# Decoder layer on one NeuronCore: maximum and subtraction of the attention scores over two sequences at a time

## The chip, the cores and the metric

The kernel runs on one NeuronCore of a Trainium2 chip. The metric is the device time of one execution in microseconds (us); lower is better. TensorE, VectorE, ScalarE, GpSimd and the DMA queues of that core run side by side and wait for each other through semaphores only.

## The reference, cut to what matters

One decoder layer over 32 sequences of 128 tokens and 128 features: a gated recurrent block, cross attention to a context, and a mixture of eight experts, each followed by a residual sum and a layer norm. The change touches the cross attention alone, whose softmax runs over the eight heads (axis 1), not over the keys:

```python
q = proj_split(Q, W_Q)          # [b, h=8, s=128, dh=16]
k = proj_split(K, W_K)
v = proj_split(V, W_V)
scores = jnp.einsum('bhqd,bhkd->bhqk', q, k) / jnp.sqrt(jnp.float32(dh))
attn = jax.nn.softmax(scores, axis=1)      # over the heads
ctx = jnp.einsum('bhqk,bhkd->bhqd', attn, v)
```

For each sequence the scores are 128 keys (partitions) by 8 heads by 128 queries, so the softmax needs, for every key and query, the maximum over 8 heads, eight differences, eight exponentials, a sum over the heads and a division.

## The kernel before, in words

The work is written for each engine by hand, in program order; an engine runs its list strictly in that order and each instruction waits on semaphores. The 32 sequences form eight groups (u = 0 to 7) of four sequences (j = 0 to 3). A software pipeline goes through units a = -2 to 6; in unit a each engine works on the layer norm after the recurrent block of group a+2, on the scores of group a+1, on the softmax and context of group a, and on the routing of groups a-1 and a-2. After the units come the last attention steps and 39 expert tiles, whose weights are loaded from HBM by the SyncE queue.

The scores of a sequence go through these steps:

- TensorE, `scores(u, k)` (L428): the scores of two sequences, j = 2k and 2k+1, into the four PSUM banks `pair`. There is one such buffer, so `scores(u, 1)` waits until both subtractions of `scores(u, 0)` are done (semaphore `shifted`).
- VectorE, `maximum(u, j)` (L939): the maximum over the heads from PSUM into `mx`, one sequence of 128x1024 numbers at a time; a `link` makes VectorE wait for its end. `shift(u, j)` (L945) then writes scores minus maximum into `E[:, j]`. `E` has one place for each j, so it waits until TensorE has used up the weights of the same j of the group before (`ctx_ready`).
- ScalarE, `exps(u, j)` (L661): exponential in place, 128x1024.
- TensorE, `head_sum(u, j)` (L442): the sum over the heads into the one bank `SM`; it waits for `exps(u, j)` and, as that bank has no second copy, for the reciprocal of the sequence before (`recip_ready`).
- VectorE, `inverse(u, j)` (L955): the reciprocal `re`. GpSimd, `normalize(u, j)` (L1261): `E` times `re`. TensorE, `context(u, j)` (L455): the weighted values.

In unit a TensorE's list reads: `context(a-1, 3)`, `queries(a+1)` (L403), `head_sum(a, 1)`, `project`, `mix`, `context(a, 0)`, `head_sum(a, 2)`, `scores(a+1, 0)`, `context(a, 1)`, `positions` (L502 to L507), `head_sum(a, 3)`, `values` (L412), `context(a, 2)`, `head_sum(a+1, 0)`, `turn_x2`, `scores(a+1, 1)`, `route_logits`, `turn_x1`. So between the end of the first pair of scores of group a+1 and the sum that needs the first exponential of that group there stand five short pieces of TensorE work. VectorE's list of unit a is:

```python
inverse(a, 1); ln2(a - 1); best_rank(a - 2); ln1(a + 2); inverse(a, 2)
maximum(a + 1, 0); own_positions(a - 2); shift(a + 1, 0); count(a - 2)
inverse(a, 3); maximum(a + 1, 1); shift(a + 1, 1); gate_score(a - 2)
inverse(a + 1, 0); maximum(a + 1, 2); best_logit(a - 1)
maximum(a + 1, 3); shift(a + 1, 2); shift(a + 1, 3)
```

GpSimd's list of unit a ends with `normalize(a, 2)`, `ln1_power`, `places`, `normalize(a, 3)`, two scatters of routed rows (L1331), `normalize(a+1, 0)`, two scatters, `normalize(a+1, 1)`. After the last unit VectorE builds the first table of expert tiles (L1084 on), for which the loads of expert weights wait.

Of the kernel before, what the change touches and what calls it, by code (L numbers as in the profile page):

```python
# [22 lines left out]
ALU = mybir.AluOpType  # L23
ACT = mybir.ActivationFunctionType
AX = mybir.AxisListType
# [5 lines left out]
P = 128  # L31
NSEQ = 32
UB = 4
UN = NSEQ // UB
UT = UB * P
H, DH = 8, 16
# [26 lines left out]
def at_least(eng, sem, n):  # L63

    if isinstance(n, int) and n <= 0:
        return
    eng.wait_ge(sem, n)
# [24 lines left out]
def decoder_program(nc, x_t, x_tok, ctx_t, wz_t, wx_t, wx_rows, wdt_t, small, a_log, wout_t, wqkvo_t,  # L92
                    wred_t, wg, w1b, w2, consts, out):
    ctx = ExitStack()
    with ctx:
        def sb(name, shape, dt=F32):
            return ctx.enter_context(nc.sbuf_tensor(name, shape, dt))
# [9 lines left out]
        pair = ps[:, 0:RG, :].rearrange("p g (v k q) -> p (g v) k q", v=HV, k=2)  # L107
# [42 lines left out]
        mx = sb("mx", [P, 2, P]); E = sb("E", [P, 4, H, P])  # L150
# [56 lines left out]
        def rows_turned():  # L207

            return ps[:, 2, 0:P]
# [16 lines left out]
        def real(u):  # L226

            return 0 <= u < UN
# [94 lines left out]
        def _(pe):  # L323
# [92 lines left out]
            def scores(u, k):  # L416

                if real(u):
                    if k == 0:
                        pe.wait_ge(S["qbd_ready"], u + 1)  # L420
                    if u == 0:
                        pe.wait_ge(S["k_copied"], 1)
                        pe.wait_ge(S["z_gated"], UN - 1)
                    at_least(pe, S["shifted"], UB * u + 2 * k)
                    for j in (2 * k, 2 * k + 1):
                        for g in range(RG):
                            rows = slice(g * HV * DH, (g + 1) * HV * DH)
                            last = mm(pair[:, g * HV:(g + 1) * HV, j % 2, :], kt[rows, u, j * P:(j + 1) * P],  # L428
                                      qbd[rows, u % NB, :, j, :], start=True, stop=True, tile_position=(g * HV * DH, 0))
                    last.then_inc(S["scores"], 1)  # L430
# [87 lines left out]
            def turn_rows(t):  # L518

                if t < NT:  # L520
                    if t == 0:
                        pe.wait_ge(S["shifted"], UB * UN)
                    pe.wait_ge(rows_in[t % NI], 16 * (t // NI + 1))
                    at_least(pe, S["rowT_copied"], t)
                    tr(rows_turned(), xr[:, t % NR, 0:P], ident).then_inc(S["rowT"], 1)  # L525

            def hidden(t):

                if t < NT:
                    pe.wait_ge(w1_in[t % NX], 16 * (t // NX + 1))  # L530
                    if t < 2:
                        pe.wait_ge(S["shifted"], UB * UN)
                    at_least(pe, S["gelu"], t - 1)
                    pe.wait_ge(S["rowT_copied"], t + 1)
                    for c in range(FC):
                        last = mm(ps[:, t % 2, c * P:(c + 1) * P], w1t[:, t % NX, c * P:(c + 1) * P],  # L536
                                  xrT[:, t % NQ, :], start=True, stop=True)
                    last.then_inc(S["hidden"], 1)
# [89 lines left out]
        def _(act):  # L628
            A = nc.scalar.activation
            link = Chain(act, S["act"])  # L630
# [26 lines left out]
            def exps(u, j):  # L657

                if real(u):
                    act.wait_ge(S["shifted"], UB * u + j + 1)  # L660
                    A(E[:, j, :, :], E[:, j, :, :], ACT.Exp).then_inc(S["exp_ready"], 1)  # L661

            def variance_x1(u):
# [175 lines left out]
        def _(dve):  # L839
            V = nc.vector  # L840
            link = Chain(dve, S["dve"])
# [58 lines left out]
            def router():  # L900

                dve.wait_ge(S["router_pow"], 1)
                link(V.tensor_scalar(g8[:, 18:19], g8[:, 17:18], 1e-4, None, ALU.max))
                link(V.reciprocal(g8[:, 18:19], g8[:, 18:19]))
                V.tensor_scalar(g8[:, 0:16], wgs[:, :], g8[:, 18:19], None, ALU.mult).then_inc(S["router_norm"], 1)
# [7 lines left out]
            def router_kept():  # L913

                dve.wait_ge(S["wg_turned"], 1)
                V.tensor_copy(wgT[:, :], W2[0:16, 0:NE]).then_inc(S["wgT_ready"], 1)
                dve.wait_ge(S["router_mm"], 1)
                link(V.tensor_copy(wr[:, :], W2[:, 16:16 + NE]))

                V.tensor_copy(pr[:, 0, :], wr[:, :]).then_inc(S["wr_kept"], 1)  # L920
# [11 lines left out]
            lg = W2[:, 0:UB * NE].rearrange("p (t e) -> p t e", t=UB)  # L932
            pos = W0[:, 0:UB * NE].rearrange("p (t e) -> p t e", t=UB)

            def maximum(u, j):

                if real(u):
                    dve.wait_ge(S["scores"], 2 * u + j // 2 + 1)
                    link(V.tensor_reduce(mx[:, j % 2, :], pair[:, :, j % 2, :].rearrange("p h q -> p q h"), AX.X, ALU.max))  # L939

            def shift(u, j):

                if real(u):
                    at_least(dve, S["ctx_ready"], UB * u + j - 3)
                    V.tensor_tensor(E[:, j, :, :], pair[:, :, j % 2, :],  # L945
                                    mx[:, j % 2, :].unsqueeze(1).to_broadcast([P, H, P]),
                                    ALU.subtract).then_inc(S["shifted"], 1)

            def inverse(u, j):

                if real(u):
                    i = UB * u + j
                    dve.wait_ge(S["summed"], i + 1)
                    at_least(dve, S["attn_ready"], i - 1)
                    V.reciprocal(re[:, j % 2, :], SM).then_inc(S["recip_ready"], 1)  # L955
# [10 lines left out]
            def early_gate(u):  # L966

                dve.wait_ge(S["yd_ready"], 1)
                dve.wait_ge(S["z_gated"], u + 1)
                for c in range(2):  # L970
                    last = V.tensor_tensor(sz[:, u, c, :].rearrange("p (b l) -> p b l", b=UB),  # L971
                                           sz[:, u, c, :].rearrange("p (b l) -> p b l", b=UB),
                                           yd[:, c, :].unsqueeze(1).to_broadcast([P, UB, P]), ALU.mult)
                last.then_inc(S["g_ready"], 1)

            def ln1(u):

                if real(u):
                    dve.wait_ge(S["mixed"], u + 1)
                    dve.wait_ge(xk_in[u % 2], 16 * (u // 2 + 1))  # L980
                    at_least(dve, S["x1_ready"], u)
                    V.tensor_tensor(xs[:, :, :], W0.rearrange("p (b d) -> p b d", b=UB),
                                    xk[:, u % 2, :].rearrange("p (b d) -> p b d", b=UB),
                                    ALU.add).then_inc(S["ln1_sum"], 1)
                    dve.wait_ge(S["ln1_sum"], u + 1)
                    layer_norm(xs, st, mv, nm, S["ln1_var"])

            def ln2(u):

                if real(u):  # L990
                    dve.wait_ge(S["proj"], u + 1)
                    at_least(dve, S["x2_ready"], u)
                    dve.wait_ge(S["x1_kept"], u + 1)
                    V.tensor_tensor(xs2[:, :, :], W2.rearrange("p (b d) -> p b d", b=UB),
                                    x1r[:, u % 2, :, :], ALU.add).then_inc(S["ln2_sum"], 1)
                    dve.wait_ge(S["ln2_sum"], u + 1)
                    layer_norm(xs2, st2, mv2, nm2, S["ln2_var"])
# [10 lines left out]
            def best_rank(u):  # L1008

                if real(u):  # L1010
                    dve.wait_ge(S["ranked"], u + 1)
                    V.tensor_reduce(r4[:, 1, :], rk[:, :, :], AX.X, ALU.max).then_inc(S["best"], 1)
# [116 lines left out]
            def unit(a):  # L1129
                if a == -2:  # L1130
                    early_gate(0)
                    early_gate(1)
                    router()
                inverse(a, 1)
                ln2(a - 1)
                best_rank(a - 2)
                ln1(a + 2)
                if a == -2:
                    router_kept()
                    position_tables()  # L1140
                inverse(a, 2)
                maximum(a + 1, 0)
                own_positions(a - 2)
                shift(a + 1, 0)
                count(a - 2)
                inverse(a, 3)
                maximum(a + 1, 1)
                shift(a + 1, 1)
                gate_score(a - 2)
                inverse(a + 1, 0)  # L1150
                maximum(a + 1, 2)
                best_logit(a - 1)
                maximum(a + 1, 3)
                shift(a + 1, 2)
                shift(a + 1, 3)

            for a in range(-2, UN - 1):
                unit(a)
# [290 lines left out]
```

## Time and profile before

| | us |
|---|---|
| median of 3 runs | 305.99 |
| lowest and highest of them | 304.39, 307.66 |
| the profiled execution's own time | 308.94 |
| its span, first to last instruction | 307.1 |
| TensorE busy with matmuls in the span | 263.4 (86%) |
| VectorE busy | 236.0 (77%) |
| GpSimd busy | 200.2 (65%) |
| ScalarE busy | 180.1 (59%) |

The profiled execution lasted 308.94 us, of which 1.84 us lie outside the span. The attention units fill roughly the stretch from 38 to 190 us, and the expert tiles the stretch from 190 to 290 us.

### The profile page before, as it was taken

To read this page: it belongs to the slowest core of one execution; us is meant where nothing else is said; L and a number is where in the kernel's file an instruction comes from. 1 tells how busy PE (TensorE), PEld (TensorE's weight loads), DVE (VectorE), ACT (ScalarE), POOL (GpSimd) and SP (SyncE) were. 2 spreads that over 40 slices of the span, in tenths; PEclk is the share of its full clock that TensorE was granted. 3 is DMA by queue.
4 is the path that set the end of the run, shared out by engine and by line. 5 is a ranking of instruction groups with operands and counts; after the bars stand their busy time and mean duration, and the time that the engine had idled before them with its cause. 6 is when DMAs were issued, how large, how long until landed. Compare 5 with 4: busy or idle time off the path is not lost.

```text
span 307.1 us, 7640 instructions
## 1 busy us (share of the span) xinstructions
PE 263.4 (86%) x2452; PEld 222.1 (72%) x2452; DVE 236.0 (77%) x693; ACT 180.1 (59%) x448; POOL 200.2 (65%) x206
## 2 busy tenths in 40 slices
PE   3999769999999999999999977859975999999700
PEld 3444547878888788887887866759874999899600
DVE  4994088899899999999999986446786587768930
ACT  4654468284566746667456533438556588799810
POOL 4305945756848798997989887554477573365770
PEclk9999799999999999999999997979999799999955
DMA  5981020020201802010000011746438877887100
GB/s 151 357 318 35 2 68 0 3 70 0 70 3 26 334 22 79 26 34 24 17 11 28 2 35 40 210 145 175 131 113 222 230 213 203 270 251 226 37 23 0
DMA packets 19894, 32.30 MB, mean 105 GB/s; under 512 B 3758, under 2 KB 9218, under 8 KB 19728
## 3 DMA queue, kind: packets, MB, share of 16 engines
q1 hardware_dynamic: 16832, 26.87, 29.6%
q0 software_dynamic: 2656, 4.84, 4.5%
q8 instruction: 21, 0.34, 0.4%
q10 hardware_dynamic: 368, 0.11, 0.2%
q14 instruction: 17, 0.14, 0.2%
HBM read 26.97 MB, written 5.28 MB: 105 GB/s over the span
## 4 chain that ended last, share of the span: by engine, by line
PE 61%; DVE 11%; issue 6%; POOL 6%; ACT 6%; DMA 4%; SPq 3%; POOLq 0%; ACTq 0%
PE ps L442 17%; PE ps L536 7%; PE ps L553 7%; PE ps L428 5%; PE ps L379 5%; PE ps L347 5%; PE ps L455 4%; DMA late<-in_w1b 3%; PE ps L403 3%; POOL E L1261 2%; PE ps L487 2%; POOL expert_lists L1331 2%; PE ps L356 2%; DVE E L945 2%; PE ps L467 1%
## 5 line engine op out<-in xcount | busy, mean ns | idle before, releaser
L1261 POOL TENSOR_TENSOR E<-E,re 128x1024 f32<-128x1024 f32 x31 | 73.3, 2365 | 20.1 <-DVE re L955 19.9
L442 PE MATMUL ps<-E,cst 128*128 128x128 f32 x512 | 66.7, 284 | 6.3 <-DVE re L955 3.9
L442 PEld LDWEIGHTS ps<-E,cst 128*128 128x128 f32 x512 | 60.8, 195 | 14.7 <-ACT E L661 8.3
L1361 POOL DMA_INDIRECT out<-ot,xr x39 | 38.5, 986 | 26.5 <-ACT ot L810 19.8
L536 PE MATMUL ps<-xrT,late 128*128 128x128 f32 x312 | 43.5, 284 | 4.7 <-DMA late<-in_w1b 4.2
L553 PE MATMUL ps<-sz,late 128*128 x312 | 43.5, 284 | 4.5 <-DVE rsd L1174 2.1
L800 ACT ACTIVATE late<-ps,late 128x128 f32<-128x128 f32 x156 | 44.7, 386 | 0.0
L536 PEld LDWEIGHTS ps<-xrT,late 128*128 128x128 f32 x312 | 39.6, 199 | 5.7 <-DMA late<-in_w1b 4.8
L553 PEld LDWEIGHTS ps<-sz,late 128*128 128x128 f32 x312 | 39.1, 197 | 5.7 <-issue 5.6
L1331 POOL DMA_INDIRECT expert_lists<-x,idx x32 | 32.0, 1000 | 16.5 <-DVE x L1039 8.2
L939 DVE TENSOR_REDUCE mx<-ps 128x128 f32<-128x1024 f32 x32 | 38.6, 1206 | 3.9 <-PE ps L428 2.8
L661 ACT ACTIVATE E<-E 128x1024 f32<-128x1024 f32 x32 | 33.7, 1053 | 12.0 <-DVE E L945 11.8
L945 DVE TENSOR_TENSOR E<-ps,mx 128x1024 f32<-128x1024 f32 x32 | 38.4, 1220 | 0.7
L955 DVE RECIPROCAL re<-ps 128x128 f32<-128x128 f32 x32 | 30.5, 952 | 6.2 <-PE ps L442 6.0
L792 ACT ACTIVATE xrT<-ps 128x128 f32<-128x128 f32 x39 | 11.1, 284 | 26.5 <-PE ps L525 26.2
L1165 DVE SCALAR_TENSOR_TENSOR xb<-late,xr 128x128 f32<-128x128 f32 x39 | 13.7, 351 | 15.5 <-PE ps L536 15.4
L1271 POOL TENSOR_TENSOR sz<-sz,yd 128x512 f32<-128x512 f32 x12 | 14.8, 1267 | 11.2 <-DVE sz L971 11.2
L455 PE MATMUL ps<-E,vbd 128*32 128x128 f32 x512 | 20.9, 282 | 0.6 <-POOL E L1261 0.6
L810 ACT ACTIVATE ot<-rsd,nb,rs 128x128 f32<-128x128 f32 x39 | 18.1, 521 | 4.7 <-DVE nb L1198 4.7
L428 PE MATMUL ps<-qbd,kt 32*128 32x256 f32 x256 | 18.3, 400 | 0.0
L347 PE MATMUL ps<-E,wz 128*128 128x512 f32 x32 | 17.5, 672 | 0.9 <-DMA E<-in_x_t 0.9
L379 PEld LDWEIGHTS ps<-wout,sz 128*128 128x128 f32 x128 | 15.8, 199 | 1.5 <-issue 1.5
(189 smaller groups left out, 431.9 us busy)
## 6 DMA issues: line engine op xcount, KB each, us to landing
late<-in_w1b SPq DMA_DIRECT2D x39, 322.0 KB
xr<-expert_lists SPq DMA_DIRECT2D x39, 65.0 KB, 3.2
E<-in_x_t SPq DMA_DIRECT2D x8, 256.0 KB, 6.4
qbd<-in_ctx_t SPq DMA_DIRECT2D x8, 256.0 KB, 6.5
xk<-in_x_tok SPq DMA_DIRECT2D x8, 256.0 KB, 3.3
ct_in<-in_ctx_t SPq DMA_DIRECT2D x8, 256.0 KB, 3.0
sz<-in_w SPq DMA_DIRECT2D x1, 2048.0 KB, 9.8
out<-ot,xr POOLq DMA_INDIRECT x39, 3.7
```

The source lines that it names most:

```text
L428: last = mm(pair[:, g * HV:(g + 1) * HV, j % 2, :], kt[rows, u, j * P:(j + 1) * P], qbd[rows, u % NB, :, j, :], start=True, stop=True, til ...
L442: last = mm(SM, ident, E[:, j, h, :], start=(h == 0), stop=(h == H - 1))
L455: last = mm(CT[pair * 2 * DH:(pair + 1) * 2 * DH, j * P:(j + 1) * P], vbd[:, u % 2, j, at:at + 2 * DH], E[:, j, 2 * pair + odd, :], start= ...
L536: last = mm(ps[:, t % 2, c * P:(c + 1) * P], w1t[:, t % NX, c * P:(c + 1) * P], xrT[:, t % NQ, :], start=True, stop=True)
L553: last = mm(ps[:, y_bank(t), 0:P], hT[:, t % GT, c * P:(c + 1) * P], w2s[:, bass.ds(e * FF + c * P, P)], start=(c == 0), stop=(c == FC - 1))
L661: A(E[:, j, :, :], E[:, j, :, :], ACT.Exp).then_inc(S["exp_ready"], 1)
L800: last = A(hT[:, t % GT, c * P:(c + 1) * P], ps[:, t % 2, c * P:(c + 1) * P], ACT.Gelu, bias=w1t[:, t % NX, FF + c:FF + c + 1])
L939: link(V.tensor_reduce(mx[:, j % 2, :], pair[:, :, j % 2, :].rearrange("p h q -> p q h"), AX.X, ALU.max))
L945: V.tensor_tensor(E[:, j, :, :], pair[:, :, j % 2, :], mx[:, j % 2, :].unsqueeze(1).to_broadcast([P, H, P]), ALU.subtract).then_inc(S["shi ...
L1261: G.tensor_tensor(E[:, j, :, :], E[:, j, :, :], re[:, j % 2, :].unsqueeze(1).to_broadcast([P, H, P]), ALU.mult).then_inc(S["attn_ready"], 1)
L1331: G.indirect_dma_start(out=lists, out_offset=bass.IndirectOffsetOnAxis(ap=idx[:, u % 2, t:t + 1], axis=0), in_=x2[:, u % 2, t, :], in_offs ...
L1361: G.indirect_dma_start(out=out, out_offset=bass.IndirectOffsetOnAxis(ap=xr[:, t % NR, P + 1:ROW].bitcast(U32), axis=0), in_=ot[:, t % NO, ...
```

## The change

VectorE's maximum and subtraction now take both sequences of a pair in one instruction each: the maximum reads 128x2048 numbers and writes 128x256, the subtraction writes 128x2048 numbers. The counts of the semaphore `shifted` go from four to two for each group, and in all waits on it with them. In VectorE's unit the second maximum and subtraction of the first pair move ahead of `count` and `inverse(a, 3)`, and the first pair's subtraction waits for `context(a, 1)` in place of `context(a, 0)`; the second pair's waits for `context(a, 3)` as a whole, where half of it waited for `context(a, 2)`.

```diff
@@ -421,7 +421,7 @@
                     if u == 0:
                         pe.wait_ge(S["k_copied"], 1)
                         pe.wait_ge(S["z_gated"], UN - 1)
-                    at_least(pe, S["shifted"], UB * u + 2 * k)
+                    at_least(pe, S["shifted"], 2 * u + k)
                     for j in (2 * k, 2 * k + 1):
                         for g in range(RG):
                             rows = slice(g * HV * DH, (g + 1) * HV * DH)
@@ -519,7 +519,7 @@
 
                 if t < NT:
                     if t == 0:
-                        pe.wait_ge(S["shifted"], UB * UN)
+                        pe.wait_ge(S["shifted"], 2 * UN)
                     pe.wait_ge(rows_in[t % NI], 16 * (t // NI + 1))
                     at_least(pe, S["rowT_copied"], t)
                     tr(rows_turned(), xr[:, t % NR, 0:P], ident).then_inc(S["rowT"], 1)
@@ -529,7 +529,7 @@
                 if t < NT:
                     pe.wait_ge(w1_in[t % NX], 16 * (t // NX + 1))
                     if t < 2:
-                        pe.wait_ge(S["shifted"], UB * UN)
+                        pe.wait_ge(S["shifted"], 2 * UN)
                     at_least(pe, S["gelu"], t - 1)
                     pe.wait_ge(S["rowT_copied"], t + 1)
                     for c in range(FC):
@@ -657,7 +657,7 @@
             def exps(u, j):
 
                 if real(u):
-                    act.wait_ge(S["shifted"], UB * u + j + 1)
+                    act.wait_ge(S["shifted"], 2 * u + j // 2 + 1)
                     A(E[:, j, :, :], E[:, j, :, :], ACT.Exp).then_inc(S["exp_ready"], 1)
 
             def variance_x1(u):
@@ -932,18 +932,18 @@
             lg = W2[:, 0:UB * NE].rearrange("p (t e) -> p t e", t=UB)
             pos = W0[:, 0:UB * NE].rearrange("p (t e) -> p t e", t=UB)
 
-            def maximum(u, j):
-
-                if real(u):
-                    dve.wait_ge(S["scores"], 2 * u + j // 2 + 1)
-                    link(V.tensor_reduce(mx[:, j % 2, :], pair[:, :, j % 2, :].rearrange("p h q -> p q h"), AX.X, ALU.max))
-
-            def shift(u, j):
-
-                if real(u):
-                    at_least(dve, S["ctx_ready"], UB * u + j - 3)
-                    V.tensor_tensor(E[:, j, :, :], pair[:, :, j % 2, :],
-                                    mx[:, j % 2, :].unsqueeze(1).to_broadcast([P, H, P]),
+            def maximum(u, k):
+
+                if real(u):
+                    dve.wait_ge(S["scores"], 2 * u + k + 1)
+                    link(V.tensor_reduce(mx[:, :, :], pair.rearrange("p h k q -> p k q h"), AX.X, ALU.max))
+
+            def shift(u, k):
+
+                if real(u):
+                    at_least(dve, S["ctx_ready"], UB * (u - 1) + 2 * k + 2)
+                    V.tensor_tensor(E[:, 2 * k:2 * k + 2, :, :], pair.rearrange("p h k q -> p k h q"),
+                                    mx[:, :, :].unsqueeze(2).to_broadcast([P, 2, H, P]),
                                     ALU.subtract).then_inc(S["shifted"], 1)
 
             def inverse(u, j):
@@ -1144,15 +1144,11 @@
                 shift(a + 1, 0)
                 count(a - 2)
                 inverse(a, 3)
-                maximum(a + 1, 1)
-                shift(a + 1, 1)
                 gate_score(a - 2)
                 inverse(a + 1, 0)
-                maximum(a + 1, 2)
+                maximum(a + 1, 1)
                 best_logit(a - 1)
-                maximum(a + 1, 3)
-                shift(a + 1, 2)
-                shift(a + 1, 3)
+                shift(a + 1, 1)
 
             for a in range(-2, UN - 1):
                 unit(a)
```

VectorE, a unit in the middle of the attention: from `inverse(a, 2)` (the first L955) over the first pair of scores (L939 maximum, L945 subtraction) and `inverse(a, 3)` (the second L955) to `gate_score` (L1033, L1039). Before:

```order
L955 RECIPROCAL re<-ps 128x128
L939 TENSOR_REDUCE mx<-ps 128x128
L1025 TENSOR_TENSOR pr<-ps,oh 128x32
L1026 TENSOR_REDUCE r<-pr 128x4
L945 TENSOR_TENSOR E<-ps,mx 128x1024
L1018 TENSOR_REDUCE cu<-oh 128x8
L955 RECIPROCAL re<-ps 128x128
L939 TENSOR_REDUCE mx<-ps 128x128
L945 TENSOR_TENSOR E<-ps,mx 128x1024
L1033 TENSOR_REDUCE r<-er 128x4
L1039 RECIPROCAL x<-r 128x4
```

The same place now:

```order
L955 RECIPROCAL re<-ps 128x128
L939 TENSOR_REDUCE mx<-ps 128x256
L1025 TENSOR_TENSOR pr<-ps,oh 128x32
L1026 TENSOR_REDUCE r<-pr 128x4
L945 TENSOR_TENSOR E<-ps,mx 128x2048
L1018 TENSOR_REDUCE cu<-oh 128x8
L955 RECIPROCAL re<-ps 128x128
L1033 TENSOR_REDUCE r<-er 128x4
L1039 RECIPROCAL x<-r 128x4
```

The second sequence's maximum and subtraction have moved up into the first's, ahead of `inverse(a, 3)`; two instructions are gone.

VectorE, the end of the last unit: the second pair of scores of group 7, `best_logit` (L1003 to L1006) between, and the first instruction of the table (L1084). Before:

```order
L939 TENSOR_REDUCE mx<-ps 128x128
L1003 TENSOR_REDUCE r<-ps 128x4
L1005 TENSOR_TENSOR least<-ps,r 128x32
L1006 TENSOR_TENSOR df<-ps,r 128x32
L939 TENSOR_REDUCE mx<-ps 128x128
L945 TENSOR_TENSOR E<-ps,mx 128x1024 x2
L1084 COPY cn<-ps 1x8
```

The same place now:

```order
L939 TENSOR_REDUCE mx<-ps 128x256
L1003 TENSOR_REDUCE r<-ps 128x4
L1005 TENSOR_TENSOR least<-ps,r 128x32
L1006 TENSOR_TENSOR df<-ps,r 128x32
L945 TENSOR_TENSOR E<-ps,mx 128x2048
L1084 COPY cn<-ps 1x8
```

Both maxima of the pair now stand ahead of `best_logit`, and one subtraction behind it does the work of two. The lists of TensorE, ScalarE and GpSimd are unchanged.

## Rows read from the trace of the kernel before

**Rows 1.** The chain that ended last, shares of the span by engine.

```profile
PE 61%; DVE 11%; issue 6%; POOL 6%; ACT 6%; DMA 4%; SPq 3%; POOLq 0%; ACTq 0%
```

**Rows 2.** Stretches: us, busy PE, PEld, DVE, ACT, POOL, granted clock, DMA share, GB/s.

```profile
92.00:111.00 19.00, 18.89 (x217) 15.98 (x216) 18.02 (x42) 11.59 (x24) 15.71 (x16) 1.00 0.43 155
...
186.00:190.00 4.00, 3.97 (x32) 3.67 (x32) 2.52 (x12) 1.36 (x3) 3.85 (x4) 0.57 0.07 17
```

**Rows 3.** TensorE in order of time, unit 5: start, us, engine, line, operation.

```profile
150.51 1.15 PE L428 MATMUL ps<-qbd,kt 32*128 32x256 f32 x16
...
152.33 2.03 PE L442 MATMUL ps<-E,cst 128*128 128x128 f32 x16
154.20 1.06 PE L412 MATMUL ps<-wqkvo,ct_in 128*128 128x128 f32 x8
155.18 0.64 PE L455 MATMUL ps<-E,vbd 128*32 128x128 f32 x16
155.76 2.05 PE L442 MATMUL ps<-E,cst 128*128 128x128 f32 x16
...
158.18 1.15 PE L428 MATMUL ps<-qbd,kt 32*128 32x256 f32 x16
...
160.73 0.64 PE L455 MATMUL ps<-E,vbd 128*32 128x128 f32 x16
```

**Rows 4.** VectorE in order of time, the same unit.

```profile
148.50 0.68 DVE L982 TENSOR_TENSOR xs<-ps,xk 128x512 f32<-128x512 f32 x1
...
151.73 1.23 DVE L939 TENSOR_REDUCE mx<-ps 128x128 f32<-128x1024 f32 x1
152.99 0.19 DVE L1025 TENSOR_TENSOR pr<-ps,oh 128x32 f32<-128x32 f32 x1
153.21 0.19 DVE L1026 TENSOR_REDUCE r<-pr 128x4 f32<-128x32 f32 x1
153.31 1.22 DVE L945 TENSOR_TENSOR E<-ps,mx 128x1024 f32<-128x1024 f32 x1
...
154.56 0.95 DVE L955 RECIPROCAL re<-ps 128x128 f32<-128x128 f32 x1
...
159.39 1.22 DVE L939 TENSOR_REDUCE mx<-ps 128x128 f32<-128x1024 f32 x1 [0.38 <-PE ps L428]
```

**Rows 5.** ScalarE, the same unit: the exponential of the first sequence.

```profile
154.56 1.06 ACT L661 ACTIVATE E<-E 128x1024 f32<-128x1024 f32 x1 [1.19 <-DVE E L945]
```

**Rows 6.** GpSimd, the same unit: `normalize(5, 3)` and the first scatter behind it.

```profile
155.59 2.36 POOL L1261 TENSOR_TENSOR E<-E,re 128x1024 f32<-128x1024 f32 x1
...
158.95 1.10 POOL L1331 DMA_INDIRECT expert_lists<-x,idx  x1 [0.99 <-DVE x L1039]
```

**Rows 7.** Group 1: VectorE's first maximum, and TensorE's sum that needs its exponential.

```profile
57.66 1.22 DVE L939 TENSOR_REDUCE mx<-ps 128x128 f32<-128x1024 f32 x1
...
61.54 2.05 PE L442 MATMUL ps<-E,cst 128*128 128x128 f32 x16
```

**Rows 8.** Group 0: the same two places.

```profile
39.84 1.22 DVE L939 TENSOR_REDUCE mx<-ps 128x128 f32<-128x1024 f32 x1
...
44.77 2.05 PE L442 MATMUL ps<-E,cst 128*128 128x128 f32 x16 [2.41 <-ACT E L661]
```

**Rows 9.** Group 7: the same two places, and its last two subtractions.

```profile
169.08 1.23 DVE L939 TENSOR_REDUCE mx<-ps 128x128 f32<-128x1024 f32 x1
...
173.57 2.05 PE L442 MATMUL ps<-E,cst 128*128 128x128 f32 x16
...
180.14 2.35 DVE L945 TENSOR_TENSOR E<-ps,mx 128x1024 f32<-128x1024 f32 x2
```

**Rows 10.** TensorE after waits: `queries` slow and at speed, and a slow `head_sum`.

```profile
33.23 2.07 PE L403 MATMUL ps<-x1T,wqkvo 128*128 128x512 f32 x2 [1.21 <-ACT x1T L699]
...
161.49 1.13 PE L403 MATMUL ps<-x1T,wqkvo 128*128 128x512 f32 x2
...
186.03 3.34 PE L442 MATMUL ps<-E,cst 128*128 128x128 f32 x16 [3.87 <-DVE re L955]
```

## The prediction, made before the changed kernel had run

> **What bounds the kernel now.** I read the chain of waits first. TensorE holds 61% of it and VectorE 11% [rows 1]. Then I read the stretches. In a unit in the middle of the attention TensorE works 18.89 of 19.00 us at the full clock, while VectorE works 18.02 [rows 2]. So TensorE sets the pace of the units, and VectorE has about 1 us to spare in each. Spare time on average says nothing of when a result is due, so the third view is the order of time around the changed place.
>
> The reader is to see a short loop there. TensorE ends `scores(6, 0)` and goes on with five pieces that need nothing of it: `context`, `positions`, `head_sum(5, 3)`, `values`, `context`. The sum `head_sum(6, 0)` at 155.76 us is the first to need the new exponential [rows 3]. Meanwhile VectorE takes the maximum at 151.73, two small instructions of `own_positions`, and the subtraction at 153.31 [rows 4]; ScalarE's exponential starts at 154.56 and ends at 154.56 + 1.06 = 155.62 [rows 5]. TensorE starts 0.14 us after that. The trip over VectorE and ScalarE (151.73 to 155.62, 3.89 us) is just hidden behind TensorE's five pieces, with 0.14 us of cover left. That 0.14 us is what the change has to pay from.
>
> **The change part by part.** *Size of the new instructions.* No row shows them. For the maximum, 128x32 numbers take 0.19 us and 128x1024 take 1.23 [rows 4], so a number more in each partition costs 1.04 / 992 = 1.05 ns, and 2048 take 1.23 + 1.07 = 2.30 us. For the subtraction, 128x512 take 0.68 us and 128x1024 take 1.22 [rows 4], which is 1.05 ns again and 2.30 us. From above, a pair costs no more than two single ones and the gap between them, 2.49 us for the maximum and 2.44 for the subtraction. From below, if the fixed part fell away altogether, 2 x (1.23 - 0.19) = 2.08 and, at 1.05 ns a number, 2.15. I take 2.30 for both, the value nearest to the rows. What VectorE saves for a pair is then 2.49 - 2.30 = 0.19 on the maxima and 2.35 - 2.30 = 0.05 on the subtractions [rows 9], 0.24 us in all, 16 times: 3.8 us of VectorE's time. As TensorE sets the pace, I count it at nothing, except in the last unit.
>
> *The first pair of scores, where the change costs.* The first exponential now waits for both sequences. From 151.73 the maximum ends at 154.03; `own_positions` takes the 0.35 us that lay between maximum and subtraction before; the subtraction goes from 154.38 to 156.68; the exponential starts 0.03 later as before, and ends at 156.71 + 1.06 = 157.77. `head_sum(6, 0)` could have started at 155.76, so TensorE waits 2.0 us. Nothing stands ahead of it in TensorE's strict order that could fill this. With the bounds above, the wait is 2.0 - 0.4 to 2.0 + 0.3 us.
>
> *What is queued behind it.* `inverse(5, 3)` stood at 154.56 [rows 4], ahead of the second maximum; now it follows the double subtraction and `count`, at about 156.8, and ends at 157.75. `head_sum(6, 0)` also waits for it, as the bank of sums has no copy: a second wait that ends within 0.02 us of the first. Were the exponential faster, the reciprocal would hold TensorE at the same point. Behind it `normalize(5, 3)` on GpSimd goes from 155.59 to 157.8 [rows 6] and ends at 160.2; TensorE wants its result for `context(5, 3)` at 160.73 + 2.0 = 162.7 [rows 3], so 2.5 us of cover remain. The scatter behind it on GpSimd's queue goes from 158.95 to about 160.3 [rows 6], less than the unit has moved by then. No DMA changes its place.
>
> *The second pair.* It starts when `scores(6, 1)` ends, at 158.18 + 1.15 + 2.0 = 161.3; the maximum ends at 163.7. Its subtraction now waits for `context(5, 3)` as a whole, which ends at 162.7 + 0.6 = 163.3 and so comes first. This new wait costs nothing; what hides it is the maximum itself, and without that it would be 0.6 us. The next user, `head_sum(6, 2)`, comes units of work later.
>
> *So every unit becomes longer by its wait.* TensorE has only 0.11 us of idle time in 19.00 to give back [rows 2], and later units wait in the same way. Groups 2 to 6 (five, of which rows 3 to 5 show the last): 5 x 2.0 = 10.0. Group 1 has no `own_positions`: 57.66 + 2.30 + 0.03 + 2.30 + 0.03 + 1.06 = 63.4 against 61.54 [rows 7], 1.8. Group 0, where TensorE has already waited 2.41 us: 39.84 + 4.66 + 1.06 = 45.56 against 44.77 [rows 8], 0.8. Group 7: 169.08 + 6.04 = 175.12 against 173.57 [rows 9], 1.55; from there to the last sums TensorE waits for VectorE (3.87 us at 186.03 [rows 10]), so the second pair's saving of 0.24 counts, leaving 1.3. Sum 13.9 us.
>
> *The clock.* After the wait of 3.87 us `head_sum` took 3.34 us in place of 2.05 [rows 10]; the granted clock of 186 to 190 us is 0.57, near 1.2 of 2.4 GHz [rows 2]. After the 2.41 us of group 0 it took 2.05, the full clock [rows 8]. In group 0 the wait grows to 2.41 + 0.8 = 3.2 us, between these; I count the slow sum there, 1.3 us. The waits of 2.0 us lie under the 2.41 that cost nothing, and I count none for them.
>
> *Sum.* 13.9 + 1.3 = 15.2 us. The table of expert tiles and all that follows wait for the end of the units, so the expert part moves as a whole. The profiled execution becomes 308.94 + 15.2 = 324.1 us. It lay 2.95 us above the median of the runs shown; on the median the forecast is 305.99 + 15.2 = 321.2 us. With both bounds of the new instructions in all eight groups (-3.2 and +2.4) and with or without the slow sum, the forecast's own range is 316.7 to 323.6.
>
> **The rivals.** *VectorE sets the pace (faster).* For it: VectorE is busy 18.02 of 19.00 us and has 11% of the chain. If the first exponential were covered in spite of its 2 us, the 3.8 us saved on VectorE would come out at the end: 302.2 us. It decides from the point where TensorE has 2.0 us more of other work ahead of `head_sum(a+1, 0)`. Against it: the order of TensorE is unchanged, and 0.14 us is all the cover there is. The Trainium skill has both sides in "Perfetto Trace Analysis", "Optimizing Scalar/DVE Operations": grouping into larger operations improves throughput where the engine is saturated, and where Scalar or Vector are not saturated but cause bubbles on other engines, breaking instructions up may let work complete sooner. By its first half the time would be 302.2, by its second half the change goes the wrong way; the rows put this place under the second.
>
> *The clock falls in every unit (slower still).* If each wait of 2 us also left TensorE at the lower clock for the sum behind it, groups 1 to 7 would pay 7 x 1.3 = 9.1 us more: 330.3 us. For it: `queries` at 33.23 took 2.07 us in place of 1.13 after a wait of only 1.21 [rows 10]. Against it: the 2.41 us of group 0. The Trainium skill, "TensorE: Matmul & The Clock Gate", "What's actually happening", says that the slow clock is the default and activity releases it; by that rule a longer wait in each unit makes this rival likelier, and the 0.57 of rows 2 agrees with it.
>
> **How the numbers follow.** The forecast gets 0.77, the clock in every unit 0.15, VectorE's pace 0.05, and 0.03 is left for a mixture in which most of the wait is found again elsewhere. A measurement here tells about 1% from no change (the three runs spread by 0.5% to either side). VectorE's 302.2 is 1.2% below, so I split its 0.05 into 0.03 faster and 0.02 same; 0.01 of the mixture is within 1% too; the rest is slower, 0.94. The range goes from the forecast's lower end to the clock's time: 316.5 to 330.5.
>
> **What would show it right or wrong.** Right: VectorE's maximum and subtraction at 2.2 to 2.4 us each; before each `head_sum(a+1, 0)` TensorE idle for 1.6 to 2.3 us, released by ScalarE's exponential or VectorE's reciprocal; units of about 21 us in place of 19; the stretches behind the units as long as before, only later. Wrong: double instructions much shorter or longer than that; no wait at that sum; granted clock near 0.5 after each wait; or a wait at `context(a, 3)` or at the second subtraction that I have put at nothing.

## The result, and the profile after

The changed kernel takes 327.48 us in the median (326.71 to 328.42), the kernel before 305.97 (304.39 to 307.66): a ratio of 1.070, 95% interval 1.064 to 1.077. It is 21.5 us slower. The prediction said 15.2 us slower, 321.2 us, with a stated range of 316.5 to 330.5. Its forecast's own range, worked out from its terms, was 316.7 to 323.6, and the result lies above that.

The chain that ended last, of the changed kernel, against [rows 1]:

```profile
PE 47%; DVE 25%; issue 7%; ACT 7%; DMA 5%; SPq 3%; POOL 2%; POOLq 0%; ACTq 0%; DVEq 0%
```

VectorE's share has gone from 11% to 25%, though it works less than before. The costliest groups have the two new instructions (line, engine, operation, count | busy us, mean ns | idle before):

```profile
L939 DVE TENSOR_REDUCE mx<-ps 128x256 f32<-128x2048 f32 x16 | 36.6, 2287 | 5.5 <-PE ps L428 4.6
...
L945 DVE TENSOR_TENSOR E<-ps,mx 128x2048 f32<-128x2048 f32 x16 | 36.5, 2284 | 0.2
```

Both take 2.29 and 2.28 us where 2.30 was forecast. A stretch of 21 us in the middle of the attention reads (us, busy PE, PEld, DVE, ACT, POOL, granted clock, DMA share, GB/s):

```profile
121.00:142.00 21.00, 18.30 (x210) 15.48 (x210) 17.13 (x31) 11.65 (x23) 16.15 (x17) 1.00 0.11 38
```

TensorE, which worked 18.89 of 19.00 us [rows 2], now stands still for 2.7 of 21. The same unit as in [rows 3], TensorE in order of time (start, us, and in brackets the idle time before and its releaser):

```profile
142.91 1.15 PE L428 MATMUL ps<-qbd,kt 32*128 32x256 f32 x16
...
147.01 1.13 PE L412 MATMUL ps<-wqkvo,ct_in 128*128 128x128 f32 x8 [0.25 <-DVE r L1026]
...
150.20 2.05 PE L442 MATMUL ps<-E,cst 128*128 128x128 f32 x16 [1.49 <-ACT E L661]
...
152.62 1.15 PE L428 MATMUL ps<-qbd,kt 32*128 32x256 f32 x16
...
156.78 1.10 PE L403 MATMUL ps<-x1T,wqkvo 128*128 128x512 f32 x2 [0.96 <-ACT x1T L699]
...
164.82 1.15 PE L428 MATMUL ps<-qbd,kt 32*128 32x256 f32 x16
```

There are three waits in it. From the first `scores` to the `head_sum` that needs the new exponential it is now 150.20 - 142.91 = 7.29 us; before it was 155.76 - 150.51 = 5.25 [rows 3]. The difference, 2.04, is the forecast wait; 0.25 of it falls earlier, ahead of `values`, which needs a bank that `own_positions` must read first. The wait of 0.96 ahead of `queries` (L403) was not forecast. The unit, from one first `scores` to the next, is 164.82 - 142.91 = 21.91 us long. Before, it took 150.51 - 131.38 = 19.13 us, from this row to the first of [rows 3]:

```profile
131.38 1.15 PE L428 MATMUL ps<-qbd,kt 32*128 32x256 f32 x16
```

`queries` of [rows 10] followed the second `scores` of [rows 3] by 161.49 - 158.18 = 3.31 us, and now follows by 156.78 - 152.62 = 4.16.

VectorE in the same unit:

```profile
144.12 2.29 DVE L939 TENSOR_REDUCE mx<-ps 128x256 f32<-128x2048 f32 x1
...
146.78 2.28 DVE L945 TENSOR_TENSOR E<-ps,mx 128x2048 f32<-128x2048 f32 x1
...
149.09 0.95 DVE L955 RECIPROCAL re<-ps 128x128 f32<-128x128 f32 x1
...
153.83 2.29 DVE L939 TENSOR_REDUCE mx<-ps 128x256 f32<-128x2048 f32 x1 [0.58 <-PE ps L428]
...
156.49 0.18 DVE L1006 TENSOR_TENSOR df<-ps,r 128x32 f32<-128x32 f32 x1
156.59 2.28 DVE L945 TENSOR_TENSOR E<-ps,mx 128x2048 f32<-128x2048 f32 x1
```

And ScalarE's two instructions that the waits name:

```profile
149.09 1.06 ACT L661 ACTIVATE E<-E 128x1024 f32<-128x1024 f32 x1 [3.83 <-DVE E L945]
...
155.28 0.60 ACT L699 ACTIVATE x1T<-ps 128x512 f32<-128x512 f32 x1 [1.89 <-PE ps L390]
```

The exponential ends at 149.09 + 1.06 = 150.15 and `head_sum` starts 0.05 us later. Ahead of `queries` the trace names the copy `x1T`, but that ended at 155.88, and TensorE started at 156.78. A releaser that had long been done is not the one. `queries(u)` has a further wait in the code, on `diff_ready`, which the last instruction of `best_logit` (L1006) raises, because the logits and the queries use the same PSUM bank (`W2` in the code); that instruction ends at 156.49 + 0.18 = 156.67, 0.11 us before `queries` starts. Before, it stood between two short maxima; now it stands behind one double maximum.

### The profile page after: what moved, and what is told of

Its sections match the earlier page's. It is cut to its first block, busy times and chain, and to the rows that moved or that the text cites. A ratio compares the mean times of both kernels' runs of the same rounds, so it can differ in the third digit from the quotient of the medians.

```text
span 325.0 us, 7593 instructions
## 1 busy us (share of the span) xinstructions
PE 266.1 (82%) x2452; PEld 224.0 (69%) x2452; DVE 233.1 (72%) x661; ACT 180.1 (55%) x448; POOL 200.1 (62%) x206
## 4 chain that ended last, share of the span: by engine, by line
PE 47%; DVE 25%; issue 7%; ACT 7%; DMA 5%; SPq 3%; POOL 2%; POOLq 0%; ACTq 0%; DVEq 0%
PE ps L442 14%; DVE mx L939 7%; DVE E L945 6%; PE ps L536 6%; PE ps L553 5%; PE ps L428 5%; DMA late<-in_w1b 4%; PE ps L347 4%; PE ps L379 3%; ACT E L661 3%; PE ps L403 3%; DVE re L955 2%; PE ps L487 2%; PE ps L356 2%; PE ps L467 1%
## 5 line engine op out<-in xcount | busy, mean ns | idle before, releaser
L442 PE MATMUL ps<-E,cst 128*128 128x128 f32 x512 | 69.2, 292 | 18.2 <-ACT E L661 14.3
L442 PEld LDWEIGHTS ps<-E,cst 128*128 128x128 f32 x512 | 64.2, 203 | 26.8 <-ACT E L661 17.6
L1357 POOL DMA_INDIRECT out<-ot,xr x39 | 38.4, 985 | 24.1 <-ACT ot L810 16.8
L955 DVE RECIPROCAL re<-ps 128x128 f32<-128x128 f32 x32 | 30.6, 955 | 29.8 <-PE ps L442 29.5
L536 PE MATMUL ps<-xrT,late 128*128 128x128 f32 x312 | 42.6, 281 | 3.4 <-DMA late<-in_w1b 1.8
L536 PEld LDWEIGHTS ps<-xrT,late 128*128 128x128 f32 x312 | 38.7, 195 | 5.0 <-DMA late<-in_w1b 4.0
L939 DVE TENSOR_REDUCE mx<-ps 128x256 f32<-128x2048 f32 x16 | 36.6, 2287 | 5.5 <-PE ps L428 4.6
L945 DVE TENSOR_TENSOR E<-ps,mx 128x2048 f32<-128x2048 f32 x16 | 36.5, 2284 | 0.2
L1161 DVE SCALAR_TENSOR_TENSOR xb<-late,xr 128x128 f32<-128x128 f32 x39 | 13.7, 350 | 13.4 <-PE ps L536 12.5
L428 PE MATMUL ps<-qbd,kt 32*128 32x256 f32 x256 | 19.3, 417 | 0.0
L455 PEld LDWEIGHTS ps<-E,vbd 128*32 128x32 f32 x512 | 12.0, 109 | 5.8 <-issue 3.5
```

The source lines that it names most:

```text
L442: last = mm(SM, ident, E[:, j, h, :], start=(h == 0), stop=(h == H - 1))
L455: last = mm(CT[pair * 2 * DH:(pair + 1) * 2 * DH, j * P:(j + 1) * P], vbd[:, u % 2, j, at:at + 2 * DH], E[:, j, 2 * pair + odd, :], start= ...
L939: link(V.tensor_reduce(mx[:, :, :], pair.rearrange("p h k q -> p k q h"), AX.X, ALU.max))
L945: V.tensor_tensor(E[:, 2 * k:2 * k + 2, :, :], pair.rearrange("p h k q -> p k h q"), mx[:, :, :].unsqueeze(2).to_broadcast([P, 2, H, P]), ...
L1357: G.indirect_dma_start(out=out, out_offset=bass.IndirectOffsetOnAxis(ap=xr[:, t % NR, P + 1:ROW].bitcast(U32), axis=0), in_=ot[:, t % NO, ...
```

## The experiments

Theory A: the change has two separate costs in a unit, the late first exponential (2.04 us) and the late `best_logit` (about 0.8 us). Theory B: the late `queries` are a consequence of the first, through ScalarE's list, as the releaser `x1T` suggests. In all but e3, e7 and e8 a pair of scores is put back to one sequence at a time, or the parts are mixed; the counts of `shifted` go with it and are left out of the diffs.

**e1, the second pair merged alone.**

```diff
-maximum(a + 1, 0); own_positions(a - 2); shift(a + 1, 0); count(a - 2); inverse(a, 3)
+maximum_one(a + 1, 0); own_positions(a - 2); shift_one(a + 1, 0); count(a - 2)
+inverse(a, 3); maximum_one(a + 1, 1); shift_one(a + 1, 1)
```

> The first pair of scores is taken one sequence at a time as before, the second pair in one instruction each as after the change (both maxima ahead of best_logit). Theory A, two separate costs in a unit: (1) the first exponential waits for both sequences, 2.04 us; (2) best_logit, moved behind the double maximum, holds the next queries on TensorE (both use the same PSUM bank), about 0.8 us in each of five units. Then (1) is gone and (2) stays: no wait of TensorE at the head_sum that follows values and context, queries start about 0.8 us later than before after the second scores, units of about 20 us, total 306 + 4 = 310 us (308 to 312). Theory B, the late queries are a consequence of (1), since the trace names the copy x1T on ScalarE, whose list is pushed back by the late exponential: then both are gone, 306 us (305 to 307).

312.0 us beside 303.73 of the kernel before on that chip, ratio 1.027 (1.015 to 1.039). TensorE over one unit:

```profile
134.85 1.15 PE L428 MATMUL ps<-qbd,kt 32*128 32x256 f32 x16
...
142.52 1.15 PE L428 MATMUL ps<-qbd,kt 32*128 32x256 f32 x16
...
146.67 1.10 PE L403 MATMUL ps<-x1T,wqkvo 128*128 128x512 f32 x2 [0.96 <-ACT x1T L699]
...
154.72 1.15 PE L428 MATMUL ps<-qbd,kt 32*128 32x256 f32 x16
```

There is no wait at the first exponential, and the whole 0.96 us ahead of `queries` is still there, with the exponential as early as before. Theory B falls. The unit takes 154.72 - 134.85 = 19.87 us, 0.74 more than before. Of the 8.3 us between the medians, five such units give 3.7 and two slow sums (places where `head_sum` and its neighbours run at the lower clock) in the profiled execution about 3.3; the rest is not assigned.

**e2, the first pair merged alone.**

```diff
-maximum(a + 1, 1); best_logit(a - 1); shift(a + 1, 1)
+maximum_one(a + 1, 2); best_logit(a - 1); maximum_one(a + 1, 3)
+shift_one(a + 1, 2); shift_one(a + 1, 3)
```

> The first pair in one instruction each, the second pair one sequence at a time with best_logit between its maxima as before. Theory A: the wait at the first exponential stays (TensorE 1.4 to 2.0 us idle ahead of head_sum), the late queries are gone: units of about 21.1 us, total 327.5 - 4.2 = 323.3 us (321 to 325). Theory B: the queries are as late as in the changed kernel, 327.5 us (326 to 329).

321.26 us beside the same 303.73, ratio 1.058 (1.049 to 1.068). TensorE over one unit:

```profile
139.71 1.15 PE L428 MATMUL ps<-qbd,kt 32*128 32x256 f32 x16
...
147.00 2.05 PE L442 MATMUL ps<-E,cst 128*128 128x128 f32 x16 [1.49 <-ACT E L661]
...
149.42 1.15 PE L428 MATMUL ps<-qbd,kt 32*128 32x256 f32 x16
...
160.90 1.15 PE L428 MATMUL ps<-qbd,kt 32*128 32x256 f32 x16
```

The wait at the first exponential is as long as in the changed kernel, and none is left ahead of `queries`. The unit takes 21.19 us, 2.06 more than before. The two costs add up: 0.74 + 2.06 = 2.80, and the changed kernel's unit is 21.91 - 19.13 = 2.78 longer.

**e3, the changed kernel with best_logit ahead of the second double maximum.**

```diff
-maximum(a + 1, 1); best_logit(a - 1); shift(a + 1, 1)
+best_logit(a - 1); maximum(a + 1, 1); shift(a + 1, 1)
```

> The changed kernel with one line moved: best_logit ahead of the second double maximum. Theory A: queries start again about 3.3 us after the second scores begin in place of 4.2, units of about 21.1 us in place of 21.9, total about 323.3 us (321 to 325). Theory B: no change, 327.5 us (326 to 329).

325.47 us, ratio 1.070 (1.059 to 1.081): nearly nothing was won, against the expectation. The wait ahead of `queries` is gone, as theory A has it, but units take 21.57 us and not 21.1. VectorE, from the end of one unit into the next (the first row and the last row are 11.0 us apart), and then TensorE:

```profile
133.04 0.19 DVE L1017 TENSOR_REDUCE r<-ps 128x4 f32<-128x32 f32 x1 [1.54 <-PE ps L487]
...
133.47 2.28 DVE L939 TENSOR_REDUCE mx<-ps 128x256 f32<-128x2048 f32 x1
...
144.00 2.23 DVE L939 TENSOR_REDUCE mx<-ps 128x256 f32<-128x2048 f32 x1
```

```profile
142.34 1.15 PE L428 MATMUL ps<-qbd,kt 32*128 32x256 f32 x16
...
146.82 1.13 PE L412 MATMUL ps<-wqkvo,ct_in 128*128 128x128 f32 x8 [0.57 <-DVE r L1040]
```

Now VectorE waits 1.54 us for the logits ahead of the maximum. From there on it runs without a pause into the next unit, where its next double maximum starts 144.00 - 142.34 = 1.66 us after the `scores` started; in the changed kernel that was 144.12 - 142.91 = 1.21. What `queries` won, the next first exponential gives back in part: the units of groups 2 to 5 are 1.8 us shorter in all than in the changed kernel. From the first `scores` of group 6 to the `head_sum` behind the table e3 loses 1.6 us again (205.10 - 163.91 = 41.19 us, against 206.12 - 164.82 = 41.30 with a slow sum of 1.7 in it); there `head_sum` has two waits that the changed kernel has not, 0.28 us at 166.15 and 0.58 at 182.70.

**e4, the second pair merged alone, with best_logit ahead of it.** The two edits of e1 and e3 together.

> First pair one sequence at a time, second pair in one instruction each with best_logit ahead of it: neither of the two costs is left, so theory A says units of 19.1 us and 306 us (304.5 to 307), with the 0.24 us that VectorE saves on a pair worth nothing where TensorE sets the pace. If VectorE's own time counted (the rival of the prediction), 8 x 0.24 = 1.9 us would come off: 304 us. Theory B: also 306 us.

307.46 us, ratio 1.012 (1.004 to 1.020), where no loss was expected. One row of VectorE and one of TensorE in the same unit:

```profile
140.27 0.19 DVE L1017 TENSOR_REDUCE r<-ps 128x4 f32<-128x32 f32 x1 [1.25 <-PE ps L487]
```

```profile
135.68 2.05 PE L442 MATMUL ps<-E,cst 128*128 128x128 f32 x16 [0.16 <-ACT E L661]
```

It is the same wait for the logits. Behind it VectorE's list runs without a pause over the next first pair of scores, whose maximum starts 1.67 us after the `scores` (149.57 to 151.24) in place of 1.22 [rows 3, rows 4]. So what VectorE has to do between the logits and the first exponential becomes the pace: units of 19.43 us and a wait of 0.16 us at the first exponential in each, from group 3 on. From the scores of group 1 to the `head_sum` behind the table the stretch is 2.0 us longer than before; the rest of the 3.7 us between the medians is not explained.

**e5 and e6, half of the merge, with the reciprocal early or late.** Both take the first pair's maximum in one instruction and its subtractions one by one; the second pair is taken one sequence at a time, as before the change. In e6 `inverse(a, 3)` stands behind both subtractions, as in the changed kernel.

```diff
 maximum(a + 1, 0); own_positions(a - 2); shift_one(a + 1, 0)
-count(a - 2); inverse(a, 3); shift_one(a + 1, 1)
+shift_one(a + 1, 1); count(a - 2); inverse(a, 3)
```

(e5 has the line with the minus, e6 the line with the plus.)

> First pair: the maximum over both sequences in one instruction, but the subtraction one sequence at a time, with count and inverse(a, 3) between the two subtractions as before; second pair as before the change. The first exponential then waits for one longer maximum only: 151.73 + 2.29 + 0.35 + 1.22 + 0.03 + 1.06 = 156.7 in the times of the kernel before, 0.9 us after head_sum could start, and the reciprocal of inverse(a, 3) ends at the same time. Theory A (the wait follows the length of what stands ahead of the first exponential): half the wait of e2, 0.9 to 1.0 us a unit, about 6 to 7 us over the kernel before, no late queries. A rival by which merging costs something of its own (a dearer instruction, another state of the memory) rather than by the delay of the first exponential: the same 2 us as e2, 14 to 17 us over the kernel before.

> As e5, but inverse(a, 3) stands behind both subtractions, as it does in the changed kernel. The first exponential is as early as in e5. If the reciprocal is a second wait of the same length, as the prediction has it (head_sum needs the bank of sums that inverse(a, 3) reads), TensorE waits 2.0 us a unit all the same, now released by VectorE's reciprocal and not by ScalarE: 14 to 17 us over the kernel before. If the exponential alone holds head_sum, it is as fast as e5: 6 to 7 us over the kernel before.

e5 takes 310.81 us, ratio 1.015 (1.009 to 1.020), and e6 318.23, ratio 1.040 (1.035 to 1.045), beside 306.26. TensorE over one unit of e5, then of e6:

```profile
133.11 1.15 PE L428 MATMUL ps<-qbd,kt 32*128 32x256 f32 x16
...
139.33 2.05 PE L442 MATMUL ps<-E,cst 128*128 128x128 f32 x16 [0.42 <-ACT E L661]
...
153.22 1.15 PE L428 MATMUL ps<-qbd,kt 32*128 32x256 f32 x16
```

```profile
137.22 1.15 PE L428 MATMUL ps<-qbd,kt 32*128 32x256 f32 x16
...
144.55 2.02 PE L442 MATMUL ps<-E,cst 128*128 128x128 f32 x16 [1.53 <-DVE re L969]
...
158.41 1.15 PE L428 MATMUL ps<-qbd,kt 32*128 32x256 f32 x16
```

e5's unit is 20.11 us long, 0.98 more than before: the cost follows the length of what stands ahead of the first exponential. e6 has the first exponential as early as e5 has, and still its unit takes 21.19 us, the 2.06 of e2, now released by VectorE's reciprocal. So the second wait of the prediction is real. In the changed kernel the reciprocal ends at 149.09 + 0.95 = 150.04, 0.11 us ahead of the exponential, and e6 shows that an earlier exponential alone wins nothing in a unit; an earlier reciprocal alone was not run. The totals are lower than I wrote (4.6 and 12.0 us more than the kernel before). From the first `scores` to the `head_sum` behind the table e5 takes 190.37 - 35.62 = 154.75 us and e6 197.49 - 35.61 = 161.88, which is 6.3 and 13.4 more than before and nearer to what I wrote; why a part of it is not found again at the end stays open.

**e7, the changed kernel once more.** No edit.

> The changed kernel once more, beside the kernel before and the other experiments on one chip: 20 to 23 us over the kernel before. Theory A has its units at 21.9 us again, and the slow clock after the wait of 3.2 us of group 0 again. If the slow sums at 178.73 come from the place in the program, they are there again; if they come from where a wait happens to fall, they are elsewhere or absent, and the span moves by about 1.7 us for each.

326.78 us, ratio 1.069 (1.063 to 1.076). The slow sums, first of the profile of the changed kernel, then of e7:

```profile
43.64 3.78 PE L442 MATMUL ps<-E,cst 128*128 128x128 f32 x16 [3.22 <-ACT E L661]
47.35 2.07 PE L428 MATMUL ps<-qbd,kt 32*128 32x256 f32 x16
...
178.73 1.82 PE L403 MATMUL ps<-x1T,wqkvo 128*128 128x512 f32 x2 [0.95 <-ACT x1T L699]
180.35 2.92 PE L442 MATMUL ps<-E,cst 128*128 128x128 f32 x16
```

```profile
43.84 2.05 PE L442 MATMUL ps<-E,cst 128*128 128x128 f32 x16 [3.23 <-ACT E L661]
...
82.02 2.97 PE L442 MATMUL ps<-E,cst 128*128 128x128 f32 x16 [1.80 <-ACT E L661]
...
134.02 1.93 PE L403 MATMUL ps<-x1T,wqkvo 128*128 128x512 f32 x2 [0.95 <-ACT x1T L699]
...
157.59 1.60 PE L403 MATMUL ps<-x1T,wqkvo 128*128 128x512 f32 x2 [0.95 <-ACT x1T L699]
```

The same program has them in other places, and the slow clock that I expected again in group 0 is not there. After the wait of group 0 (3.22 and 3.23 us) TensorE was slow once (granted clock 0.50 from 43.6 to 47.3 us) and at full speed the other time (1.00).

**e8, the kernel before with the first table behind the reciprocal.**

```diff
-first_table()
 inverse(z, 1)
+first_table()
```

> The kernel before with one line moved: the first table of expert tiles behind inverse(7, 1) on VectorE. In the kernel before, TensorE waits 3.87 us for that reciprocal while VectorE builds the table (2.5 us), and then runs slowly. Theory: TensorE's wait falls to about 1.3 us and the slow sum goes; the next sum still waits for an exponential that hangs on ln2, so 1 to 3 us come off in all, 0.3 to 1% below the kernel before. Rival: the table, about 1 us later, holds the first expert weights, and nothing is won (within 0.5%).

308.14 us beside 306.26, ratio 1.007 (1.004 to 1.009). Nothing was won, as the rival has it, though the kernel is 0.7% slower and not within 0.5%; the theory missed. TensorE at the end of the attention:

```profile
181.78 2.02 PE L442 MATMUL ps<-E,cst 128*128 128x128 f32 x16 [1.34 <-DVE re L955]
...
189.36 0.21 PE L502 MATMUL ps<-base_b,ones_b 128*128 128x32 bf16 x1 [4.31 <-POOL oh L1314]
...
189.88 3.75 PE L442 MATMUL ps<-E,cst 128*128 128x128 f32 x16 [0.19 <-ACT E L661]
```

The wait for the reciprocal fell to 1.34 us as expected, and 4.31 us came back two steps later at `positions`, followed by the slow sum. The wait had only moved. Why VectorE came later than before, and not at the same time, is seen in its rows: one instruction of the table took 2.50 us. First the kernel before, then VectorE and GpSimd of e8:

```profile
182.78 0.16 DVE L1047 CAST cn<-cni 1x8 f32<-1x8 int32 x1
```

```profile
181.89 2.50 DVE L1047 CAST cn<-cni 1x8 f32<-1x8 int32 x1
```

```profile
182.00 2.36 POOL L1261 TENSOR_TENSOR E<-E,re 128x1024 f32<-128x1024 f32 x1
```

The reciprocal, now early, let GpSimd's `normalize` start at 182.00, in the middle of the table; the cast ended at 184.39, 0.03 us after `normalize` did. Before, `normalize` started only behind the table, at 185.97. Counted from the first `scores`, VectorE began on the layer norm behind reciprocal and table 186.29 - 35.83 = 150.46 us later, and before the edit 185.80 - 37.55 = 148.25. That the cast waited for `normalize` is suggested by these times and was not tested apart. What the later table did to the loads of expert weights stays open.

**e9, merged in the last pair alone.** The first pair of every group and the second pair of groups 0 to 6 are taken one sequence at a time, as before the change.

```diff
+if a == UN - 2:
+    maximum(a + 1, 1); best_logit(a - 1); shift(a + 1, 1)
+else:
     maximum_one(a + 1, 2); best_logit(a - 1); maximum_one(a + 1, 3)
     shift_one(a + 1, 2); shift_one(a + 1, 3)
```

> The kernel before, with the maxima and subtractions merged in one place alone: the second pair of scores of group 7, behind which TensorE waits for VectorE. No queries follow there, and no first exponential hangs on it. Theory: VectorE's saving counts here and only here; from the scores of group 7 to the head_sum behind the table it takes 0.2 to 0.6 us less than 18.17 us, so 305.7 us against 306.26, less than the runs scatter (0.998 to 1.000 of the kernel before). Rival: the saving is taken back by the expert part, no difference at all in the end, though the stretch is shorter.

305.2 us beside 305.97, ratio 0.999 (0.994 to 1.004): no difference that can be told. The stretch itself is shorter, TensorE:

```profile
166.00 1.15 PE L428 MATMUL ps<-qbd,kt 32*128 32x256 f32 x16
...
183.89 3.75 PE L442 MATMUL ps<-E,cst 128*128 128x128 f32 x16 [3.56 <-DVE re L969]
```

183.89 - 166.00 = 17.89 us, against 18.17 of the kernel before: 0.28 us less, close to the saving of 0.24 that the prediction worked out for a pair. This is the one place found where merging shortens anything.

## Why the prediction came out as it did

From the first `scores` to the `head_sum` behind the table the kernel before took 186.03 - 37.55 = 148.48 us, of which group 7 had 186.03 - 167.86 = 18.17 [rows 10]. First its rows, then those of the changed kernel:

```profile
37.55 1.15 PE L428 MATMUL ps<-qbd,kt 32*128 32x256 f32 x16
...
167.86 1.15 PE L428 MATMUL ps<-qbd,kt 32*128 32x256 f32 x16
```

```profile
35.61 1.15 PE L428 MATMUL ps<-qbd,kt 32*128 32x256 f32 x16
...
206.12 3.61 PE L442 MATMUL ps<-E,cst 128*128 128x128 f32 x16 [3.58 <-DVE re L955]
```

The changed kernel takes 206.12 - 35.61 = 170.51 us, 22.0 more, as much as the whole loss of 21.5. (The two profiled executions differ by less, 17.9 us: the one before was 2.95 us above its median, slow at its start and with one long wait for expert weights.) Term by term, in us:

| term | forecast | measured |
|---|---|---|
| group 0 | 0.8 | 0.8 |
| group 1 | 1.8 | 1.9 |
| groups 2 to 6, first exponential | 5 x 2.0 = 10.0 | 10.1 |
| groups 2 to 6, `queries` behind `best_logit` | 0 | 3.6 |
| group 7 to the sum behind the table | 1.3 | 1.3 |
| slow sums | 1.3 | 4.3 |
| sum | 15.2 | 22.0 |

- *The total* fell into the stated range by luck. The forecast's own range ended at 323.6; the stated one reached to 330.5 only because of the rival of a slow clock in every unit, which did not come true. What filled the gap is the term that was put at nothing and the larger slow sums.
- *The trip over VectorE and ScalarE* was sized right: 2.29 and 2.28 us for the instructions, and a first `head_sum` that comes 2.05 to 2.09 us later in groups 3 to 6 and 1.88 in group 2, which has no `own_positions`, like group 1. e2 has it alone, e5 has half of it. The idle time just ahead of that sum is 1.49 us, less than the 1.6 to 2.3 named as a sign, because 0.25 us are spent ahead of `values`; the unit of 21.9 us is longer than the "about 21" named.
- *The second wait* for the reciprocal, forecast to end within 0.02 us of the first, was there (e6); in the changed kernel it ended 0.11 us before the first.
- *The step that failed is the second pair.* The prediction counted it at nothing, having weighed only the wait of its subtraction and the next user of its exponentials. What stands behind the merged maximum on VectorE is also `best_logit`, and behind that, over a PSUM bank, TensorE's `queries`. e1 shows this cost alone: 0.74 us a unit. That TensorE "has only 0.11 us of idle time in 19.00 to give back" was right; it says that a wait is not made up later, and not that no second one comes.
- *The clock* was sized wrongly, and its place was right in one execution of two. The prediction took one slow sum of 1.3 us in group 0, and none behind waits of 2.0 us, as the 2.41 us of group 0 had cost nothing. The profile after has one there, of 3.78 + 2.07 - 2.05 - 1.15 = 2.65 us, and one of 1.7 at 178.73; e7 has none there and three others of 1.6 to 1.7, one of them behind a wait of 1.80 us. The length of a wait alone does not decide it: 3.23 us went by without a slow sum, and 0.95 us had one behind it in some units and not in others. The rival of a slow clock in every unit did not come true; a slow clock in some units did. The Trainium skill, "TensorE: Matmul & The Clock Gate", "What's actually happening", says that activity releases a clock that is slow by default; the granted clock of 0.50 behind the 3.22 us agrees, and the 1.00 behind the 3.23 us shows that a single wait is too coarse a measure of it.
- *The rival on VectorE's pace* was wrong for the change, as VectorE worked less and TensorE waited more. e4 shows the kind of place where it would be right: with 1.25 us of waiting put into VectorE's list, what stands behind that wait does set the pace. The Trainium skill, "Perfetto Trace Analysis", "Optimizing Scalar/DVE Operations", advises breaking instructions up where the engine is not saturated but causes bubbles on others, and grouping them where it is saturated. e2 (2.06 us more a unit) agrees with the first half and e9 (0.28 us less where TensorE waits for VectorE) with the second.

## What to carry to other kernels

Before two instructions are merged, ask how much later the first of the two results comes, who uses it first, and how much other work that user's strict order has ahead of it to hide the delay. Then go down the list of the engine that issues the merged instruction and ask of each instruction behind it who waits for that one, also where it is only a bank to be freed. Where a wait in a trace names an instruction that ended long before, read the other waits of that instruction in the code.

## What the runs showed of the hardware that was not expected

A cast of 8 numbers on VectorE took 2.50 us in e8 and 0.16 us before. It ended 0.03 us after a GpSimd instruction of 2.36 us that had started 0.11 us behind it. That GpSimd, released earlier, held VectorE here is suggested by the times and not shown.

VectorE saved little by merging, as forecast: over all sixteen pairs its maxima and subtractions fell from 38.6 + 38.4 to 36.6 + 36.5 us, 0.24 us a pair. The merge could never have won more than these 3.9 us.

TensorE's slow sums came and went in the same program. Behind `queries` waits of 0.95 us the changed kernel had one slow place in five and its second profile two in five, each costing about 1.7 us; behind the wait of 3.2 us of group 0 two of four profiles had one (the changed kernel and e2; not e3 and e7), behind the waits of 1.49 us none. What else decides it, these runs do not tell.
